# Latent attention of 16 heads of 32: a chunk loop with shared stages is replaced by a stream of heads

## The chip, the cores and the metric

The kernel runs on one core of one Trainium2 chip. The metric is the device time of one launch, in microseconds (us). TensorE multiplies, VectorE and ScalarE read its results out of PSUM, GpSimd splits weights and issues some transfers, SyncE issues the loads. The profile writes PE, DVE, ACT, POOL and SP for them.

## The reference: four layers in a row, of which the last attention matters here

For each of 2 batch entries the kernel runs four attention layers and two MLPs over an activation of 512 rows of 512. All arithmetic is fp32: where a product is written as three matmuls (`mm3`), each operand has been split into a high and a low part (fp32r), and high x high, high x low and low x high are added. The part that changes is the fourth layer, with 512 queries, 1024 context rows and 16 heads of 32:

```
keys   = concat(context[1024, 512], x[512, 512])          # 1536 rows
q      = x @ q_w + q_b                                    # 512 x 512
kv     = keys @ kv_w + kv_b                               # 1536 x 1024, columns of k and v alternate
for each head h of 16:                                    # 32 columns each
    s  = (q_h / 32) @ k_h.T, blocked where the key mask says so     # 512 x 1536
    p  = exp(s - max(s))
    o_h = (p @ v_h) / sum(p)
x3     = x + o @ out_w + out_b
```

## The kernel before

The kernel is a list of stages; every engine runs its part of each stage in program order, with semaphores between engines and a barrier at the end of a stage (L232). One batch entry passes all stages, then the other. The fourth layer is the stage that `narrow("l3", ...)` (L540) emits, behind a stage that transposes x (`Turn`, L269, L280, L295) and before a normalisation (L1977 and on).

`narrow` has a hardware loop over C = 4 chunks of 128 columns, that is 4 heads. Ahead of it GpSimd clears buffers and builds selection matrices (L754 to L781), and only then does SyncE ask for the first weights (`sp.wait_ge(sel_done, ...)`, L733). GpSimd splits the weights (L800, L804). A chunk has three phases, one behind the other:

- Projections and stacks. TensorE multiplies K, V and Q of the chunk (7 jobs of 12 matmuls of 512 columns, L146 to L148), and builds for each of the 4 heads a tile of 98 rows in which the head's high and low parts lie under each other, by multiplying with the selection matrices (L854, L856 for keys, L865, L867 for queries; ScalarE evicts them, L990, L994). V of the chunk is transposed (L846, L980).
- Scores for the maxima. For each head and each 128 queries, 3 matmuls of 512 columns (L886) fill one of two slots of 3 banks, and VectorE takes the maximum of 128x1536 in one instruction with the mask added (L1056). The negated maxima go into 2 rows of the query stack through TensorE (L871) once all four parts of a head are there (L1069, L1072).
- Tiles. For each of 12 key tiles and each of the 4 heads TensorE multiplies the scores again, transposed and with the maximum subtracted (L904), ScalarE takes the exponential (L1008), TensorE multiplies four such tiles with V in fp32 (L916), and VectorE adds them up for the sum of the softmax (L1086); ones times that sum (L932), the reciprocal (L1101) and the product (L1106) end the chunk. The output projection of a chunk (L146 to L148, added at L1115) lies in the next chunk, the last one behind the loop (L1119).

The order is one list for all engines:

```
for r, u in enumerate(order):             # 4 heads
    for lt in range(LT):                  # 4 x 128 queries
        plan.append(("s", r, u, lt))      # scores, maximum
...
for t_ in range(T + 2):                   # 12 key tiles
    for j in range(4):                    # 4 heads
        plan.append(("st", t_, j))        # scores again, exponential
    plan.append(("add", t_))
    ...
    if 1 <= t_ <= T:
        plan.append(("pv", t_ - 1))
```

## Time and profile before

| | us |
|---|---|
| median of 3 runs (4587.53, 4593.94, 4596.66) | 4593.94 |
| the profiled execution, its own time | 4589.6 |
| its span in the profile | 4587.5 |
| the stage `narrow`, first batch entry, from the end of the transposing stage (1762) to its last addition (2178.1) | 416 |
| busy in the whole span: PE, DVE, ACT, POOL | 4056.1, 2695.9, 1991.9, 1156.2 |

The times of the profile are from the span's start. A group of instructions has its busy time, the mean of one in ns, and after the bar the idle time of the engine just ahead of them with what ended it. A fp32 matmul has two records, a fp32r matmul one; a matmul's record is longer than the pitch at which matmuls follow each other. The second batch entry repeats the first: its stage ends its additions at 4461.4.

### The profile page before, as it was taken

The page shows a single profiled execution, that of the slowest core. Times are in us where ns is not written, and L with a number is a line of the kernel's source. Part 1 is how long each engine was busy: PE and PEld are TensorE (multiplying, and loading weights), DVE is VectorE, ACT ScalarE, POOL GpSimd, SP SyncE. Part 2 cuts the span into 40 slices and gives each one's busy share as a digit, 9 for nine tenths or more (in the row PEclk, how much of TensorE's full clock was granted, in tenths as well). Part 3 has the DMA queues.
Part 4 walks back from the last instruction along what each step waited for, and adds up shares of the span by engine and source line. Part 5 has one row for each costly group of instructions (what it writes and reads, how often), then busy time and mean ns, then how long its engine had stood idle before and what let it go on. Part 6 is the DMA issues. An engine that isn't in the chain of part 4 may idle for free.

```text
span 4587.5 us, 59979 instructions
## 1 busy us (share of the span) xinstructions
PE 4056.1 (88%) x21554; PEld 3049.9 (66%) x21554; DVE 2695.9 (59%) x4228; ACT 1991.9 (43%) x3484; POOL 1156.2 (25%) x1228
## 2 busy tenths in 40 slices
PE   6899699997999977898878996999979999779878
PEld 5655488886888865554665554888868888654546
DVE  2588556556556554666425885556565566546664
ACT  2488334434344422554225883344433344225542
POOL 1542213313123223000216422123222232220002
PEclk9999799998999988998889997999989999889989
DMA  1210101101011021000223101011010110210002
GB/s 66 60 38 17 46 26 42 41 18 46 21 42 42 17 62 43 10 2 0 73 74 69 29 17 51 21 42 42 17 47 28 35 42 17 68 38 9 2 12 71
DMA packets 159349, 165.76 MB, mean 36 GB/s; under 512 B 17862, under 2 KB 122507, under 8 KB 159123
## 3 DMA queue, kind: packets, MB, share of 16 engines
q1 hardware_dynamic: 143762, 146.96, 10.7%
q0 software_dynamic: 15360, 15.76, 2.0%
q8 instruction: 145, 2.38, 0.2%
q14 instruction: 82, 0.66, 0.0%
HBM read 144.84 MB, written 2.10 MB: 32 GB/s over the span
## 4 chain that ended last, share of the span: by engine, by line
PE 67%; DVE 13%; issue 7%; ACT 6%; POOL 2%; DVEq 2%; DMA 1%; POOLq 0%; SPq 0%; ACTq 0%
PE ps L146 16%; PE ps L148 15%; PE ps L147 15%; PE ps L1755 4%; PE ps L1369 3%; DVE w_pt_lo L1887 3%; PE ps L904 2%; DVE w_mx L1870 2%; PE ps L1381 2%; PE ps L886 2%; PE ps L916 2%; PE ps L1357 1%; DVE l_pt L1056 1%; POOL g_qs L1239 1%; ACT w_p L1814 1%
## 5 line engine op out<-in xcount | busy, mean ns | idle before, releaser
L1887 DVE TENSOR_TENSOR w_pt_lo<-ps,w_pt_hi 128x512 fp32r<-128x512 f32 x512 | 335.0, 686 | 154.0 <-ACT w_pt_hi L1821 154.0
L1676 POOL CAST w_wo_hi<-w_raw 128x1024 fp32r<-128x1024 f32 x32 | 35.0, 1094 | 1325.5 <-PE ps L148 1325.5
L1821 ACT ACTIVATE w_pt_hi<-ps 128x512 fp32r<-128x512 f32 x512 | 281.3, 596 | 200.6 <-PE ps L1755 200.6
L1494 DVE CUSTOM_DVE_ANT_0 g_units<-ps,g_mask 128x1024 f32<-128x1024 f32 x256 | 311.3, 1218 | 81.2 <-PE ps L1357 81.1
L1870 DVE TENSOR_REDUCE w_mx<-ps 128x1 f32<-128x1024 f32 x256 | 312.1, 1219 | 31.4 <-PE ps L148 29.7
L1755 PE MATMUL ps<-ident,w_p 128*128 128x128 f32 x2048 | 279.0, 275 | 39.7 <-DVE w_pt_lo L1887 39.7
L1369 PE MATMUL ps<-ident,g_units 128*128 128x128 f32 x2048 | 290.7, 283 | 20.4 <-ACT g_turned L1448 18.1
L1440 ACT ACTIVATE g_units<-g_units,g_nmx 128x1024 f32<-128x1024 f32 x256 | 294.6, 1151 | 18.7 <-DVE g_nmx L1494 15.7
L1755 PEld LDWEIGHTS ps<-ident,w_p 128*128 128x128 f32 x2048 | 235.2, 140 | 96.4 <-DVE w_pt_lo L1887 67.0
L1369 PEld LDWEIGHTS ps<-ident,g_units 128*128 128x128 f32 x2048 | 221.2, 142 | 100.1 <-issue 64.2
L148 PE MATMUL ps<-w_wv_hi,CT_lo 128*128 128x256 f32 x1024 | 285.9, 279 | 0.0
L146 PE MATMUL ps<-w_wv_hi,CT_hi 128*128 128x256 f32 x1024 | 285.8, 279 | 0.0
L147 PE MATMUL ps<-w_wv_lo,CT_hi 128*128 128x256 f32 x1024 | 285.8, 279 | 0.0
L1814 ACT ACTIVATE w_p<-ps,w_nm 128x1024 f32<-128x1024 f32 x256 | 281.1, 1098 | 0.0
L1812 ACT ACTIVATE w_ex<-w_xl,w_nm 128x1 f32<-128x1 f32 x256 | 75.5, 295 | 417.7 <-DVE w_nm L1876 417.7
L1846 DVE SCALAR_TENSOR_TENSOR w_k_lo<-ps,cols,w_k_hi 128x512 fp32r<-128x512 f32 x128 | 96.1, 751 | 246.1 <-ACT w_k_hi L1796 246.1
L1056 DVE CUSTOM_DVE_ANT_0 l_pt<-ps,l_mask 128x1536 f32<-128x1536 f32 x128 | 218.0, 1755 | 12.4 <-PE ps L886 10.0
L146 PE MATMUL ps<-CT_hi,w_wk_hi 128*128 128x512 f32 x512 | 204.4, 399 | 20.8 <-DVE w_xk_hl L1834 20.8
L146 PE MATMUL ps<-w_pt_hi,w_v_hi 128*128 128x512 f32 x512 | 217.4, 425 | 0.0
L146 PE MATMUL ps<-w_k_hi,w_q_hi 128*128 128x512 f32 x512 | 208.9, 408 | 0.0
L147 PE MATMUL ps<-CT_lo,w_wk_hi 128*128 128x512 f32 x512 | 202.7, 396 | 0.0
L148 PE MATMUL ps<-CT_hi,w_wk_lo 128*128 128x512 f32 x512 | 202.7, 396 | 0.0
(362 smaller groups left out, 10670.1 us busy)
## 6 DMA issues: line engine op xcount, KB each, us to landing
w_raw<-in_L_xattn_wk SPq DMA_DIRECT2D x32, 512.0 KB, 3.6
w_raw<-in_L_xattn_wq SPq DMA_DIRECT2D x32, 512.0 KB, 3.6
w_raw<-in_L_xattn_wv SPq DMA_DIRECT2D x32, 512.0 KB, 3.8
w_raw<-in_L_xattn_wo SPq DMA_DIRECT2D x32, 512.0 KB, 3.6
mlp_raw<-in_L_xattn_w_fc SPq DMA_DIRECT2D x64, 256.0 KB, 2.8
mlp_raw<-in_L_xattn_mlp_w SPq DMA_DIRECT2D x64, 256.0 KB, 2.8
g_qs<-g_q_hi POOLq DMA_DIRECT2D x256, 32.0 KB, 1.9
ctx_nat<-in_ctx SPq DMA_DIRECT2D x4, 1024.0 KB, 13.2
```

The source lines that it names most:

```text
L146: pe.matmul(o, a[0], b[0], start=start, stop=False, skip_group_check=True)
L147: pe.matmul(o, a[0], b[1], start=False, stop=False, skip_group_check=True)
L148: return pe.matmul(o, a[1], b[0], start=False, stop=stop, skip_group_check=True)
L1056: dve.tensor_tensor_reduce(unused[:, m % s_slots, :].rearrange("p (h w) -> p h w", h=n_hf), ps[:, s0_:s0_ + n_hf, :], madd[:, lt if row_ma ...
L1369: i = pe.transpose(ps[:, T_BANK + h, v * P:(v + 1) * P], units[:, k % U, (4 * h + v) * P:(4 * h + v + 1) * P], ident[:, :])
L1440: act.activation(units[:, k % U, :], units[:, k % U, :], ACT.Exp, bias=nmx[:, k % U:k % U + 1], scale=-1.0, accum_out=z[:, k // 32 % 2, lt ...
L1494: dve.tensor_tensor_reduce(units[:, q % U, :].rearrange("p (h w) -> p h w", h=2), ps[:, 2 * (q % 2):2 * (q % 2) + 2, :], mask[:, q % 4, :] ...
L1755: i = pe.transpose(ps[:, T_BANK + tn % 2, lt * P:(lt + 1) * P], prob[:, u, lt, v * P:(v + 1) * P], ident[:, :])
L1814: act.activation(prob[:, u, lt, :].rearrange("p (h w) -> p h w", h=2), ps[:, S_BANK + 2 * (sn % 2):S_BANK + 2 * (sn % 2) + 2, :], ACT.Exp, ...
L1821: act.activation(pt.h[:, x[2] % 4, :], ps[:, T_BANK + tn % 2, :], ACT.Copy).then_inc(t_hi, 1)
L1870: dve.tensor_reduce(mx[:, u, lt:lt + 1], ps[:, S_BANK + 2 * (sn % 2):S_BANK + 2 * (sn % 2) + 2, :], AX.XY, ALU.max).then_inc(max_own, 1)
L1887: dve.tensor_tensor(pt.l[:, x[2] % 4, :], ps[:, T_BANK + tn % 2, :], as_f32(pt.h[:, x[2] % 4, :]), ALU.subtract).then_inc(t_free, 1)
```

## The change

`latent()` takes the place of `narrow`. It has no loop instruction: the code of all 16 heads is written out, for every engine, in a list of loops n = -1 to 17 of 12 steps j. Loop n multiplies, exponentiates and sums the 12 key tiles of head n (one tile a step), and in the same loop takes the four maxima of head n + 1 (steps 0, 2, 4 and 6). Banks 0 to 2 hold the scores for the maxima, so there is one slot; banks 3 and 4 take the tiles in turn, bank 5 the product with V, banks 6 and 7 a ring of all other products. The pieces:

- K and Q of a chunk are products in the ring, cut into pieces that lie at fixed steps of loops n0+1 to n0+3, where n0 = 0, 4, 8, 12 is the first head of a chunk. V is made for all heads at once, 12 products of 12 matmuls, of which 8 lie ahead of loop -1 and 4 in it; it needs no transpose.
- The stacks are made by transfers from GpSimd's queue (`spread`): 3 copies of 32 rows of 1536 keys (192 KB) and 3 of 32 rows of 512 queries (64 KB) per head, two heads ahead, into one of 3 buffers.
- The mask is a row of the key stack, so that the maximum is a plain reduction of 128x1536.
- The negated maxima become rows 96 to 98 of the query stack by 4 small fp32 matmuls ("m", last step of a loop) and one copy by ScalarE.
- The 4 PV products that share the array are 4 key tiles of one head and not 4 heads; each head's partial products go to `parts` (ScalarE), and a "fold" product adds them up once per chunk.
- The sum of the softmax: VectorE reduces tiles 0 to 5 of a head in one instruction (z, step 7), GpSimd adds tiles 6 to 11 and that sum (6 additions of 128x512), "zq" multiplies ones with it for four heads, and VectorE takes the reciprocal.
- Nothing of GpSimd stands ahead of the weight loads; it makes one rows of the stacks (memsets of 3 rows of 4608 and of 1536) and then splits K's weights. The weights of V are split by ScalarE and VectorE.
- In the stage of the second layer (`grouped`) some semaphores are renamed and shared with the new stage, and their counts moved; its instructions stay.

The core of the diff:

```diff
-        narrow("l3", acc3, 32, 1, NK + NQ, 1.0 / 32, at["qb_3"], at["kb_3"], at["vb_3"], t["L3_xattn_q_w"],
-               t["L3_xattn_kv_w"], None, t["L3_xattn_out_w"], t["L3_xattn_out_b"], False)
+        latent()
...
+            T_BANK_, O_BANK, W_BANK = 3, 5, 6
+            S_AT, PV_AT, TAIL = {0: 0, 2: 1, 4: 2, 6: 3}, {5: 0, 9: 1}, 2
...
+            for c in range(C + 1):
+                n0 = 4 * c
+                if c:
+                    put(("zq", c - 1), [((n0, 7), ())], (n0, 8))
+                    put(("fold", c - 1), [((n0, 9), ())], (n0, 10))
+                if c == C:
+                    for lt in range(LT):
+                        put(("o", c - 1, lt), [((n0 + 1, 2 * lt), ())], (n0 + 1, 2 * lt))
+                elif c:
+                    for lt in range(LT):
+                        late = lt > 1 and c < 3
+                        where = (n0 + 3, (3, 8)[lt - 2]) if late else (n0 + 2, (5, 7, 8, 10)[lt])
+                        put(("o", c - 1, lt), [(where, ())], (where[0], where[1] + 1))
+                if c + 1 < C:
+                    put(("k", c + 1, 0), [((n0 + 1, 3), (0, 1)), ((n0 + 1, 4), (2, 3))], (n0 + 1, 6))
+                    put(("k", c + 1, 1), [((n0 + 1, 7), (0, 1)), ((n0 + 1, 8), (2, 3))], (n0 + 1, 9))
+                    put(("k", c + 1, 2), [((n0 + 1, 10), (0, 1)), ((n0 + 2, 3), (2, 3))], (n0 + 2, 4))
+                    if c == 0:
+                        put(("q", 1), [((0, 3), (0, 1)), ((0, 7), (2,)), ((0, 8), (3,))], (0, 9))
+                    if c + 2 < C:
+                        put(("q", c + 2), [((n0 + 3, 5), (0,)), ((n0 + 3, 7), (1, 2)), ((n0 + 3, 10), (3,))], (n0 + 3, 11))
+            for i, st in enumerate(range(8, KT)):
+                put(("v", st), [((-1, 1 + 2 * i), (0, 1, 2, 3))], (-1, 2 + 2 * i))
+            for n in range(-1, HEADS - 1):
+                put(("m", n + 1), [((n, 11), ())], (n, 11))
+            ring_jobs = [("k", 0, h) for h in range(HF)] + [("q", 0)] + [("v", st) for st in range(8)]
+            for n in range(-1, HEADS + TAIL):
...
+            SPLIT_IN = {0: ("k", 1), 2: ("q", 2), 4: ("k", 2), 5: ("o", 0), 6: ("q", 3), 8: ("k", 3), 9: ("o", 1),
+                        13: ("o", 2), 15: ("o", 3)}
...
+                if ring_at[x] < 2:
+                    return
+                y = ring_jobs[ring_at[x] - 2]
+                if y[0] in "kq":
+                    pe.wait_ge(kq_done, b * KQ + kq_at[y] + 1)
+                elif y[0] == "v":
...
+                if hd >= 3:
+                    pool.wait_ge(st_full, (b * HEADS + hd - 2) * KT)
+                elif hd == 2:
+                    pool.wait_ge(s_full, b * HEADS * LT + 1)
+                pool.wait_ge(kq_done, b * KQ + kq_at["q", c] + 1)
+                pool.wait_ge(kq_done, b * KQ + kq_at["k", c, HF - 1] + 1)
+                rows = slice(u * DH, (u + 1) * DH)
+                for blk in range(3):
+                    at_ = slice(DH * blk, DH * blk + DH)
+                    pool.dma_start(ks[at_, hd % 3, :], (kd.h, kd.l, kd.h)[blk][rows, :]).then_inc(head_ready[hd % 2], 16)
+                    pool.dma_start(qs[at_, hd % 3, :], (qd.h, qd.h, qd.l)[blk][rows, c % 2, :]
+                                   ).then_inc(head_ready[hd % 2], 16)
...
+            def pool_z(pool, b, hd, part):
+                n, u = b * HEADS + hd, hd % U
+                for i in (range(3), range(3, 6))[part]:
+                    if i == 0:
+                        if hd // U:
+                            ring_wait(pool, b, ("zq", hd // U - 1))
+                        pool.wait_ge(e_done, n * KT + HALF + 2)
+                        pool.tensor_tensor(zs[:, u, :], pt[:, HALF + 1, :], pt[:, HALF + 2, :], ALU.add).then_inc(z_pool, 1)
+                        continue
+                    if i < 5:
+                        pool.wait_ge(e_done, n * KT + HALF + 2 + i)
+                        more = pt[:, HALF + 2 + i, :]
+                    else:
+                        pool.wait_ge(z_dve, n + 1)
+                        more = pt[:, HALF, :]
+                    pool.wait_ge(z_pool, n * 6 + i)
+                    pool.tensor_tensor(zs[:, u, :], zs[:, u, :], more, ALU.add).then_inc(z_pool, 1)
...
+                for n in range(HEADS + 1):
+                    if n:
+                        pool_z(pool, b, n - 1, 0)
+                    if n + 2 < HEADS and (n + 2) % U:
+                        spread(pool, b, n + 2)
+                    if n:
+                        pool_z(pool, b, n - 1, 1)
+                    if n == 0:
+                        split_raw(pool, b, ("q", 1))
+                    if n in SPLIT_IN:
+                        split_raw(pool, b, SPLIT_IN[n])
+                    if n + 2 < HEADS and (n + 2) % U == 0:
+                        spread(pool, b, n + 2)
+                barrier(pool, done, b)
...
+                elif x[0] == "v":
+                    if x[1] == 0:
+                        pe.wait_ge(wv_done, (b + 1) * KC)
+                    for k in ks_of:
+                        i = mm3(pe, ring(x), lines_of(k, x[1]), wv[:, k, :], k == 0, k == KC - 1)
+                elif x[0] == "m":
+                    pe.wait_ge(max_done, b * HEADS + x[1] + 1)
+                    for lt in range(LT):
+                        i = pe.matmul(ring(x)[96:100, lt * P:(lt + 1) * P], as_f32(nmx[:, x[1] % 2, lt, :]), ident[:, :],
+                                      start=True, stop=True, skip_group_check=True)
...
+                for n in range(-1, HEADS + TAIL):
+                    for j in range(KT):
+                        if j in S_AT and n + 1 < HEADS:
+                            hd, lt = n + 1, S_AT[j]
+                            if lt == 0:
+                                pe.wait_ge(head_ready[hd % 2], (b * (HEADS // 2) + hd // 2 + 1) * 6 * 16)
+                            upto(pe, s_free, (b * HEADS + hd) * LT + lt)
+                            for h in range(HF):
+                                i = pe.matmul(ps[:, h, :], qs[0:KS, hd % 3, lt * P:(lt + 1) * P],
+                                              ks[0:KS, hd % 3, h * 512:(h + 1) * 512],
+                                              start=True, stop=True, skip_group_check=True)
+                            i.then_inc(s_full, 1)
+                        if j == 1 and 0 <= n - 1 < HEADS:
+                            pe_pv(pe, b, n - 1, 2)
+                        if 0 <= n < HEADS:
+                            g = (b * HEADS + n) * KT + j
+                            if j == 0:
+                                pe.wait_ge(rows_done, b * HEADS + n + 1)
+                                if n == 0:
+                                    for i_ in range(2):
+                                        pe.wait_ge(v_out[i_], (b + 1) * (KT // 2))
+                            upto(pe, e_done, g - 1)
+                            pe.matmul(ps[:, T_BANK_ + g % 2, :], ks[0:KM, n % 3, j * P:(j + 1) * P], qs[0:KM, n % 3, :],
+                                      start=True, stop=True, skip_group_check=True).then_inc(st_full, 1)
+                            if j in PV_AT:
+                                pe_pv(pe, b, n, PV_AT[j])
+                        for x, ks_of in slices.get((n, j), []):
+                            pe_ring(pe, b, x, ks_of)
+                barrier(pe, done, b)
...
+                for n in range(-1, HEADS + TAIL):
+                    for j in range(KT):
+                        if 0 <= n < HEADS:
+                            m = b * HEADS + n
+                            act.wait_ge(st_full, m * KT + j + 1)
+                            if n:
+                                act.wait_ge(pv_done, (m - 1) * 3 + j // 4 + 1)
+                                if j < HALF:
+                                    act.wait_ge(z_dve, m)
+                                else:
+                                    act.wait_ge(z_pool, (m - 1) * 6 + max(j - HALF, 1))
+                            act.activation(pt[:, tile_at(j), :], ps[:, T_BANK_ + (m * KT + j) % 2, :], ACT.Exp,
+                                           bias=zero_col[:, :], scale=SCALE).then_inc(e_done, 1)
+                        if j == 2 and 0 <= n - 1 < HEADS:
+                            hd = n - 1
+                            act.wait_ge(pv_done, (b * HEADS + hd + 1) * 3)
+                            if hd % U == 0 and hd:
+                                ring_wait(act, b, ("fold", hd // U - 1))
+                            act.activation(parts[:, hd % U, :], ps[:, O_BANK, :], ACT.Copy).then_inc(o_free, 1)
+                        for x in evicts.get((n, j), []):
...
+                elif x[0] == "zq":
+                    ring_wait(dve, b, x)
+                    dve.reciprocal(rzb[:, :], ring(x)).then_inc(rzb_done, 1)
+                elif x[0] == "fold":
+                    ring_wait(dve, b, x)
+                    dve.wait_ge(rzb_done, g + 1)
+                    if x[1]:
+                        ring_wait(dve, b, ("o", x[1] - 1, LT - 1))
+                    dve.tensor_tensor(a32[:, :], ring(x), rzb[:, :], ALU.mult).then_inc(a32_done, 1)
+                    dve.wait_ge(att_hi, g + 1)
+                    dve.scalar_tensor_tensor(out=att.l[:, :], in0=a32[:, :], scalar=cols[:, c_bv + x[1]:c_bv + x[1] + 1],
+                                             in1=as_f32(att.h[:, :]), op0=ALU.add, op1=ALU.subtract).then_inc(att_done, 1)
+                elif x[0] == "o":
+                    ring_wait(dve, b, x)
+                    dve.tensor_tensor(acc3[:, x[2], :], ring(x), acc3[:, x[2], :], ALU.add).then_inc(o_added, 1)
...
+            def dve_max(dve, b, hd, lt):
+                n = b * HEADS + hd
+                dve.wait_ge(s_full, n * LT + lt + 1)
+                dve.tensor_reduce(mx[:, hd % 2, lt:lt + 1], ps[:, 0:HF, :], AX.XY, ALU.max).then_inc(s_free, 1)
+                if lt == LT - 1:
+                    if hd >= 2:
+                        ring_wait(dve, b, ("m", hd - 2))
+                    dve.wait_ge(s_free, (n + 1) * LT)
+                    dve.tensor_scalar(nmx[:, hd % 2, :, 1], mx[:, hd % 2, :], -1.0, None, ALU.mult).then_inc(max_hi, 1)
+                    dve.wait_ge(max_hi, n + 1)
+                    dve.scalar_tensor_tensor(out=nmx[:, hd % 2, :, 2], in0=mx[:, hd % 2, :], scalar=-1.0,
+                                             in1=as_f32(nmx[:, hd % 2, :, 1]), op0=ALU.mult,
+                                             op1=ALU.subtract).then_inc(max_done, 1)
...
+                for n in range(-1, HEADS + TAIL):
+                    for j in range(KT):
+                        if j in S_AT and n + 1 < HEADS:
+                            dve_max(dve, b, n + 1, S_AT[j])
+                        if j == 7 and 0 <= n < HEADS:
+                            m = b * HEADS + n
+                            dve.wait_ge(e_done, m * KT + HALF)
+                            upto(dve, z_pool, m * 6)
+                            dve.tensor_reduce(pt[:, HALF, :], pt[:, 0:HALF, :].rearrange("p s n -> p n s"), AX.X,
+                                              ALU.add).then_inc(z_dve, 1)
+                        for x in evicts.get((n, j), []):
+                            dve_ring(dve, b, x)
```

The instructions that a "k", "q" or "o" product causes are the same as before: ScalarE evicts the high part of K or Q, VectorE the low part, and VectorE adds "o" to the accumulator. A product may start only when the product two places ahead of it in the ring's order has been evicted (`ring_turn`).

## Rows read from the trace of the kernel before

**Rows 1.** Windows: span, busy time (count) of PE, PEld, DVE, ACT, POOL; granted clock; DMA.
```profile
1763.00:1778.50 15.50, 0.00 (x0) 0.00 (x0) 2.97 (x7) 0.00 (x0) 10.43 (x30) 0.50 0.22 68
1806.00:1838.80 32.80, 26.22 (x108) 18.91 (x108) 30.42 (x40) 11.23 (x18) 8.03 (x12) 0.95 0.11 33
1838.80:1874.50 35.70, 34.48 (x175) 13.38 (x175) 23.04 (x40) 28.93 (x49) 0.00 (x0) 0.90 0.00 1
...
1874.60:1970.50 95.90, 84.77 (x381) 50.33 (x382) 61.81 (x88) 51.42 (x84) 8.01 (x12) 0.95 0.04 11
```

**Rows 2.** Chain of waits, first chunk: start, us, what.
```profile
1770.89 3.52 DMA l_raw_kv<-in_L_xattn_kv_w
...
1779.22 0.79 PE ps L146
...
1852.78 0.99 PE ps L916 x8
```

**Rows 3.** Timeline, scores and maxima: start, us, instruction, idle before.
```profile
1807.46 0.85 PE L886 MATMUL ps<-l_ks,l_qs 96*128 96x512 f32 x3
...
1808.50 1.76 DVE L1056 CUSTOM_DVE_ANT_0 l_pt<-ps,l_mask 128x1536 f32<-128x1536 f32 x1
...
1810.32 0.96 PE L886 MATMUL ps<-l_ks,l_qs 96*128 96x512 f32 x3 [0.38 <-DVE l_mx L1056]
```

**Rows 4.** Groups of DVE, whole span.
```profile
L1870 DVE TENSOR_REDUCE w_mx<-ps 128x1 f32<-128x1024 f32 x256 | 312.1, 1219 | 31.4 <-PE ps L148 29.7
L1056 DVE CUSTOM_DVE_ANT_0 l_pt<-ps,l_mask 128x1536 f32<-128x1536 f32 x128 | 218.0, 1755 | 12.4 <-PE ps L886 10.0
L1086 DVE TENSOR_TENSOR l_zt<-l_zt,l_pt 128x512 f32<-128x512 f32 x192 | 117.9, 687 | 9.5 <-ACT l_pt L1008 9.5
L1101 DVE RECIPROCAL l_zt<-ps 128x512 f32<-128x512 f32 x8 | 26.9, 3358 | 9.5 <-PE ps L932 9.5
L1072 DVE SCALAR_TENSOR_TENSOR l_nmx<-l_mx,l_nmx 128x4 fp32r<-128x4 f32 x32 | 5.4, 168 | 1.1
L1108 DVE SCALAR_TENSOR_TENSOR l_att_lo<-l_zt,cols,l_att_hi 128x512 fp32r<-128x512 f32 x8 | 6.0, 752 | 9.3 <-ACT l_att_hi L1018 9.3
```

**Rows 5.** Groups of POOL, whole span.
```profile
L1239 POOL DMA_DIRECT2D g_qs<-g_q_hi x256 | 130.1, 536 | 57.1 <-DVE g_q_lo L1471 57.1
L1688 POOL TENSOR_TENSOR w_row<-w_row,w_raw 128x512 f32<-128x512 f32 x64 | 82.4, 1287 | 9.4 <-issue 0.4
L1272 POOL MEMSET g_vd<- 128x3072 f32 x2 | 5.3, 2664 | 0.0
```

**Rows 6.** DMA issues: KB each, median us to landing.
```profile
g_qs<-g_q_hi POOLq DMA_DIRECT2D x256, 32.0 KB, 1.9
l_raw_kv<-in_L_xattn_kv_w SPq DMA_DIRECT2D x8, 512.0 KB, 3.5
```

**Rows 7.** Timeline: ACT in the tiles; PE products and small transposes.
```profile
1847.49 9.36 ACT L1008 ACTIVATE l_pt<-ps,l_mcol 128x512 f32<-128x512 f32 x16 [1.14 <-PE ps L904]
...
1878.44 0.39 PE L148 MATMUL ps<-CT_hi,l_wkv_lo 128*128 128x512 f32 x1
1878.67 0.39 PE L146 MATMUL ps<-CT_hi,l_wkv_hi 128*128 128x512 f32 x1
...
3202.29 1.03 PE L1755 MATMUL ps<-ident,w_p 128*128 128x128 f32 x8
```

**Rows 8.** Timeline, a VectorE and a GpSimd instruction that overlap.
```profile
1735.14 0.69 DVE L2129 TENSOR_TENSOR mlp_g_lo<-mlp_g,mlp_g_hi 128x512 fp32r<-128x512 f32 x1
1736.44 1.29 POOL L2069 TENSOR_TENSOR mlp_w_lo<-mlp_raw,mlp_w_hi 128x512 fp32r<-128x512 f32 x1
1736.62 1.67 DVE L2129 TENSOR_TENSOR mlp_g_lo<-mlp_g,mlp_g_hi 128x512 fp32r<-128x512 f32 x1
```

**Rows 9.** Timeline, the end of the stage.
```profile
2164.53 3.36 DVE L1101 RECIPROCAL l_zt<-ps 128x512 f32<-128x512 f32 x1 [1.19 <-PE ps L932]
...
2175.62 2.48 DVE L1119 TENSOR_TENSOR acc<-ps,acc 128x512 f32<-128x512 f32 x4 [5.10 <-PE ps L148]
```

824 lines of the change are left out of this document (272 added, 552 removed).

## Prediction, made before the changed kernel was run

> **What bounds the kernel now.** I read the windows first, by chunk. The fourth layer's stage takes 416 us of each batch entry, and a chunk of four heads takes 95.9 us, in which PE is busy 84.8, DVE 61.8, ACT 51.4 and POOL 8.0 [rows 1]. No engine is full (PE's records overlap, so 84.8 overstates it): a matmul of 512 columns has a record of 0.39 us and follows its neighbour after 0.23 us [rows 7]. So the phases stand in line: in the first chunk 16 maxima fill 32.8 us, of which DVE is busy 30.4; 48 tiles fill 35.7 us [rows 1], which ACT's exponentials pace at 9.36/16 = 0.585 us [rows 7]; the rest of the 95.9, 27 us, is projections and stacks on PE. The chain of waits agrees: PE, one maximum, the tiles with 0.99 us for four PV products [rows 2]. Ahead of the first chunk PE stands idle until 1779.2, waiting for selections, then weights, then their split; the transposing stage was over at 1762 [rows 1, 2]. The end of the stage is again a chain: reciprocal, att, four output products at the low clock level, additions [rows 9].
>
> **The change, part by part, for one batch entry.** DVE does the maxima of the next head while ACT exponentiates this one, so I cost a loop by its tightest chain.
>
> *Up to loop 0.* POOL starts at 1756.6 as before, now with memsets of 4608 and 1536 columns: 2.66 us for 3072 [rows 5] gives 4.0 + 1.4, small ones and drains 0.6; the split of K's weights is some 2.1, of which the low part is an operation of two inputs like the 1.29 in [rows 5]. PE begins at 1765.0 and not 1779.2. Covered: the load of K, issued at 1756.6, lands after 3.5 to 5 us [rows 6]. Then 48 matmuls of K and Q at 0.23 us, plus 1.4 for the cold start (the first seven went at 0.43 before), 12.4 us; eight V products, 96 x 0.23 = 22.0: 1799.4. V's eviction and the start of the accumulator (4 x 0.67) delay the first maximum to 1803.0. In loop -1 each maximum alternates with a V product: 2.75 + 0.7 = 3.45 us. The last maximum ends at 1814.6, its rows and "m" (eight records like those of four transposes, 1.03 us [rows 7]) at 1816.2, and the first maximum of loop 0 starts at **1817.3**.
>
> *A plain loop.* One slot instead of two means that PE may write the next scores only when the maximum is out. From PE's first score matmul to DVE's start 1.04 us pass, and 0.1 from DVE's end to PE [rows 3]. A reduction of 1536 is 1.75 us (a plain reduction of 1024, 1219 ns, costs what the masked one of 1024 does, and the masked one of 1536 is 1755) [rows 4]. Three times 2.89 and once 1.75 is 10.4. Behind it DVE has two small instructions (0.17 each, with their waits 0.45 [rows 4]) and z, a reduction of 3072 columns. No row has it: by the slope of the maxima, (1755 - 1219)/512 = 1.05 ns a column, it is 3.4; by the two-input addition of 512, 687 ns [rows 4], it would be 4.1; the reciprocal's 6.6 ns a column would give 20, for a different operation. I take 3.4, since it is a reduction. Sum **14.3 us**. ACT needs 12 x 0.585 + 0.6 + 0.6 = 8.2 and PE 12 + 12 matmuls, three PV groups of 0.99 and "m": 9.5 us without ring products, so both are under it. ACT may not overwrite tiles before z has read them, but z ends the loop, and PE has two tiles in hand.
>
> *What sticks out of it.* (a) "zq" and "fold", loops 4, 8, 12: reciprocal 3.36, product 0.69, ACT's att 0.9 with its signal, att_lo 0.75 [rows 4]. They lie behind z in DVE's order: 5.8 each, 17.4. Behind DVE's wait for att stand the next head's maxima; ACT's last exponential stands behind it too. (b) K in loops 1, 5, 9: three half products behind the last scores (4.1 us of PE), and "m" must wait until DVE has evicted K's second product, which stands behind z: that is at 16.4, then "m" 1.0 and 1.04 to the next maximum, 18.4 in all, 4.1 more each, 12.3. (c) Q's low part 0.75 in loops 0 and 3; in loop 7 "m" waits for it two places back in the ring, 3.5. Together 5.0. (d) Output additions of 0.69: those at steps 4 hide in a gap of the maxima, those behind step 6 don't: 1.4 in loops 6 and 10, 0.7 in loop 11; in loop 14 "m" waits for the third, 3.7. Together 7.2. (e) Loop 15 has no maxima: 12 exponentials and 0.6, 7.6 us. Sum: 15 x 14.3 + 17.4 + 12.3 + 5.0 + 7.2 + 7.6 = **264 us**; the last exponential ends at 2081.3.
>
> *The end.* GpSimd's last three additions follow the last exponential, 1.29 each [rows 5], with the backlog of the first three 5.4; "zq" 1.2, reciprocal 3.4, product 0.8, att 0.9, att_lo 0.9, then products and additions as before, 4.9 at the low level and 0.9: 18.6. The stage ends at 2099.9 where it ended at 2178.1 [rows 9]: **78 us less**, 156 for both entries. The second entry has the same rows.
>
> *Costed at nothing.* GpSimd per head: six additions of 1.29 and six issues of 0.54 make 11.0, and nine weight splits of 2 us over 16 loops 1.2 more; the cover is the loop of 16.5 us on average. ACT waits for its additions only from step 6 of the next loop. Uncovered, it would cost its excess over 16.5 per loop. The issue is priced for 32 KB; the new ones are 192 and 64 KB. Below: the same 0.54, if it goes by the count of a transfer's rows. Above: by bytes, 3.2 and 1.1. I take 0.54. Landing: 32 KB take 1.9 us and 512 KB 3.5 [rows 6]; the slope between them is 3.3 ns a KB, so the 768 KB of a head flow in 2.6 us at best, and in 12.9 at the rate that 32 KB per issue of 0.536 would give. Other heads have a loop for it, but the heads 4, 8 and 12 are spread only when K is evicted, at 8.4 of loops 2, 6 and 10, and needed when these end, at 14.3 to 15.7: landed at 8.4 + 3.2 + 2.3 = 13.9 or, at the other bound, 8.4 + 12.9 + 1.9 = 23.2. That is 0 to 8 us three times; I take 0, since the old transfers show no sign of a full queue. SyncE's loads have their loops. The sums of the second stage's semaphores cost nothing: its instructions are the same.
>
> The trace shows a port at work between the two engines: VectorE's addition of two SBUF tensors, else 0.69, took 1.67 while GpSimd's ran 1.29 [rows 8]. In `latent` only att_lo and V's weight splits read two SBUF tensors on DVE: 1.0 x 3 on the chain, 6 us for both entries, inside my range. The Trainium skill, "SBUF — State Buffer", section "Who interferes with whom", says that such an instruction contends with a GpSimd one that reads SBUF, and that a `tensor_reduce` never does on trn2; the row agrees with the first half, and none here shows the second. By the opposite rule z would wait for additions, up to 1.3 a loop, 40 us.
>
> **Rivals.**
> 1. *The gaps are filled and DVE's own work sets the pace.* DVE has 60 x 1.75 + 16 x 3.9 + the rest, about 200 us. For: DVE has always something behind it. Against: its order is fixed, and a maximum can't start before its scores. 64 us less per entry: 4310 us; half of it, 4374.
> 2. *z is slow.* At twice a column's time (strided by 2 KB, no row has that) it adds 3.4 x 32 = 109: 4546.
> 3. *Late stacks and more waits of the ring than I counted*, 2 us a loop: 64, 4501.
> 4. *The other side: GpSimd sets the pace.* If an issue costs by bytes, a head costs 7.7 + 3 x 3.2 + 3 x 1.1 + 1.2 = 21.8 us, 16 x 21.8 = 349, 85 more than 264, so 4607, slower. It decides above 16.5 us a head and turns the sign above 264/16 + 78/16 = 21.4. For: no row prices a large issue. Against: nothing but that the count of rows in a transfer stays near the old ones' (32 against 16), which is why I give it little.
>
> **The numbers.** 4589.6 - 156 = 4433.6 for the profiled execution; its median stands 4.3 above, so **4438 us**. Chances: the sum as built, with its bounds, 0.72; rival 1 0.08; rival 2 0.07; rival 3 beyond the range 0.06; rival 4 0.04; a change without effect, since PE's work or its clock binds in some way that I don't see, 0.03. Below, half of rival 1 (-65); above, z by the two-input price (+22), late stacks (3 x 8 x 2 = +48, of which I take half, 24) and 1 us of signals a loop (+32), 4516: **4375 to 4520**. The runs before spread over 9 us, so 0.2% (9 us) is about what can be told. Faster by more 0.93, within 0.02, slower 0.05.
>
> **What would show it.** The first K product near 1765; maxima at a pitch of 2.9 us with PE's score matmuls waiting for DVE; z at 3.3 to 3.4; plain loops of 14.3, loops 4, 8, 12 near 20 with an idle DVE only in front of att_lo, loops 1, 5, 9 near 18 with "m" late; GpSimd's issues near 0.54 and GpSimd idle a quarter of the time; the stage near 338 us where it took 416. The prediction is wrong if GpSimd has no idle time, if PE waits for transfers at step 0 of a loop, or if ACT waits for z instead of DVE for scores.

## The result: 20 us faster, where 156 were forecast

The changed kernel takes 4574.1 us (median of 9 runs, 4567.8 to 4586.7) where the kernel before takes 4593.9 (9 runs, 4587.5 to 4597.6): ratio 0.9965 [0.9955, 0.9975], faster by 0.35%. The forecast was 4438, its range 4375 to 4520. The profiled execution has a span of 4570.6 us.

The stage of the first entry ends at 2171.8 and not at 2099.9 as forecast; before it ended at 2178.1 [rows 9]. Counted from the end of the transposing stage, the stage takes 410.2 and 409.8 us in the two entries, where it took 416.1 and 415.5: 12 us less together, where 156 were forecast. The rest of the 20 lies in stretches whose instructions are the same, which differ from execution to execution by as much. The groups of the changed kernel's page and of its whole span (busy, mean ns | idle before, what ended it) answer to [rows 4] and [rows 5]:

```profile
L1774 DVE TENSOR_REDUCE h_mx<-ps 128x1 f32<-128x1536 f32 x128 | 225.1, 1758 | 177.6 <-PE ps L1666 177.4
L1565 POOL TENSOR_TENSOR h_zs<-h_zs,h_pt 128x512 f32<-128x512 f32 x160 | 204.2, 1276 | 54.6 <-ACT h_pt L1729 36.1
...
h_ks<-h_k_hi POOLq DMA_DIRECT2D x64, 192.0 KB, 2.9
```

Inside the loops of the first entry (1821.4 to 2147), the groups:

```profile
L1774 DVE TENSOR_REDUCE h_mx<-ps 128x1 f32<-128x1536 f32 x60 | 105.5, 1758 | 83.2 <-PE ps L1666 83.2
L1811 DVE TENSOR_REDUCE h_pt<-h_pt 128x512 f32<-128x3072 f32 x15 | 83.5, 5563 | 0.0
...
L1624 PE MATMUL ps<-ident,h_nmx 128*4 128x128 f32 x120 | 20.6, 329 | 34.3 <-DVE h_rzb L1757 21.8 <-DVE h_k_lo L1750 7.3 <-DVE h_q_lo L1750 4.6
L1545 POOL DMA_DIRECT2D h_ks<-h_k_hi x26 | 13.4, 515 | 26.6 <-DVE h_k_lo L1750 18.7 <-PE ps L1680 7.9
...
L1779 DVE TENSOR_SCALAR h_nmx<-h_mx 128x4 fp32r<-128x4 f32 x15 | 13.0, 865 | 1.5
```

The waits in the same stretch (total us, times, longest):

```profile
ACT h_pt L1729 <- PE ps L1680: 117.9, 97, 4.8
...
DVE h_mx L1774 <- PE ps L1666: 83.2, 53, 3.5
...
ACT h_pt L1729 <- DVE h_pt L1811: 22.1, 7, 4.2
```

Maxima (1.76) and issues (0.52 for 192 KB, landed after 2.9) are as forecast, and GpSimd rests. But z, L1811, takes 5.56 us and not 3.4, and ScalarE waits for it: 22.1 us, beside 83.2 in which VectorE waits for scores. The prediction had named it as a sign of being wrong if ScalarE waited for z instead of that; here both waits stand. Loop 1 on VectorE's timeline, with TensorE's "m" as the last row (start, us, instruction, idle before), takes 24.1 us from its first maximum to the next loop's, where the forecast has 18.4:

```profile
1839.09 1.78 DVE L1774 TENSOR_REDUCE h_mx<-ps 128x1 f32<-128x1536 f32 x1
...
1842.62 1.76 DVE L1774 TENSOR_REDUCE h_mx<-ps 128x1 f32<-128x1536 f32 x1 [1.74 <-PE ps L1666]
1847.16 1.76 DVE L1774 TENSOR_REDUCE h_mx<-ps 128x1 f32<-128x1536 f32 x1 [2.79 <-PE ps L1666]
1850.91 1.76 DVE L1774 TENSOR_REDUCE h_mx<-ps 128x1 f32<-128x1536 f32 x1 [1.99 <-PE ps L1666]
1852.77 0.17 DVE L1779 TENSOR_SCALAR h_nmx<-h_mx 128x4 fp32r<-128x4 f32 x1
...
1853.72 5.63 DVE L1811 TENSOR_REDUCE h_pt<-h_pt 128x512 f32<-128x3072 f32 x1
1859.28 0.74 DVE L1750 SCALAR_TENSOR_TENSOR h_k_lo<-ps,cols,h_k_hi 128x512 fp32r<-128x512 f32 x1
...
1860.07 1.51 PE L1624 MATMUL ps<-ident,h_nmx 128*4 128x128 f32 x8 [2.45 <-DVE h_k_lo L1750]
```

The gaps in front of the maxima are 1.7 to 2.8 us where 1.14 was forecast. Two things are open, then: how much z's length explains, and what the wider gaps are.

### The profile page after: what moved, and what is told of

The parts are those of the page before. It is cut to its first block and busy times, and to the rows that moved or that the text cites. A ratio compares the mean times of both kernels' runs of the same rounds, so it can differ in the third digit from the quotient of the medians.

```text
span 4570.6 us, 56795 instructions
## 1 busy us (share of the span) xinstructions
PE 3990.3 (87%) x21178; PEld 2985.6 (65%) x21178; DVE 2715.4 (59%) x3858; ACT 1905.4 (42%) x3326; POOL 1466.8 (32%) x1512
## 3 DMA queue, kind: packets, MB, share of 16 engines
q1 hardware_dynamic: 142166, 150.10, 10.7%
## 5 line engine op out<-in xcount | busy, mean ns | idle before, releaser
L1729 ACT ACTIVATE h_pt<-ps,zero_col 128x512 f32<-128x512 f32 x384 | 253.7, 686 | 284.6 <-PE ps L1680 241.9
L1774 DVE TENSOR_REDUCE h_mx<-ps 128x1 f32<-128x1536 f32 x128 | 225.1, 1758 | 177.6 <-PE ps L1666 177.4
L1565 POOL TENSOR_TENSOR h_zs<-h_zs,h_pt 128x512 f32<-128x512 f32 x160 | 204.2, 1276 | 54.6 <-ACT h_pt L1729 36.1
```

The lines of the kernel that those rows point to most:

```text
L1729: act.activation(pt[:, tile_at(j), :], ps[:, T_BANK_ + (m * KT + j) % 2, :], ACT.Exp, bias=zero_col[:, :], scale=SCALE).then_inc(e_done, 1)
```

## Experiments

All times are medians; "before" was run beside each set and stood at 4591.5 to 4593.2. The edits of the first set are made to the changed kernel; the later sets say what they stand on.

A whole run holds some 3755 us that no edit touches, and between the profiled executions of all kernels here this part differs by 12 us (3750.6 to 3762.7). So for edits worth 10 us or less the length of the changed stage itself says more than the median of the run. It is counted from the last instruction of the transposing stage on VectorE to the last addition to the accumulator:

| | first entry, us | second entry, us |
|---|---|---|
| before | 416.1 | 415.5 |
| changed kernel | 410.2 | 409.8 |
| e1 (z in memory order) | 368.0 | 365.8 |
| e2 (five additions a column wide) | 411.3 | 400.9 |
| e3 (zq ahead of z) | 417.0 | 412.9 |
| e4 (z in the gaps) | 357.4 | 357.2 |
| e9 (on e1, one product) | 372.1 | 375.9 |
| e10 (on e1, additions a column wide) | 359.8 | 363.2 |
| e13 (on e1, filled) | 371.5 | 371.0 |
| e17 (on e1, K early) | 367.3 | 366.7 |
| e18 (on e4, K early) | 356.9 | 357.2 |

**z itself.** My theory (A) is that z's access, six numbers 2 KB apart for each column, is what makes it long, and that this is most of the missing time. Rival B: GpSimd's additions are what the loops wait for. Rival E: the reciprocal's place behind z is.

```diff
-  pt[:, 0:HALF, :].rearrange("p s n -> p n s"), AX.X,
+  pt[:, 0:HALF, :].rearrange("p s n -> p (s n)").rearrange("p (n s) -> p n s", s=HALF), AX.X,
```

> z reads the same 3072 columns in the order in which they lie in memory, so that it adds up other elements than the reference asks for (the sums of the softmax are wrong); nothing else changes. Theory A, the step of 2 KB from one element to the next makes z slow (5.58 us where 3.4 was forecast): z takes 3.2 to 3.5 us and the kernel loses about 32 x 2.1 = 67 us, to 4507. Theory B, z is slow because GpSimd's additions run beside it: z stays at 5.6 and the time at 4574. Theory C, z is slow in itself but the loops hang on the maxima and PE's waits: z takes 3.4 and the time falls by less than 30 us.

Measured: 4488.2 us (4 runs), ratio to before 0.9775 [0.9759, 0.9792], 86 us less than the changed kernel. z's group in its whole span:

```profile
L1811 DVE TENSOR_REDUCE h_pt<-h_pt 128x512 f32<-128x3072 f32 x32 | 107.1, 3347 | 14.6 <-ACT h_pt L1729 14.6
```

The same 3072 numbers, read in memory order, take 3.35 us and not 5.56. Theory A holds. 32 times 2.2 are 71 of the 86 us.

```diff
-  pool.tensor_tensor(zs[:, u, :], zs[:, u, :], more, ALU.add).then_inc(z_pool, 1)
+  pool.tensor_tensor(zs[:, u, 0:1], zs[:, u, 0:1], more[:, 0:1], ALU.add).then_inc(z_pool, 1)
```

> Five of GpSimd's six additions per head are done on one column of 512 only (so the sums of the softmax leave out most of tiles 8 to 11 and of z); all signals stay. Theory A: z stays at 5.6 us and the time hardly moves; only the small negation ahead of z, 1.09 us where it is 0.17 when GpSimd rests, gets short: 0.9 us in some 24 loops, 4550. Theory B: z falls below 4 us and the time to 4510 or less. Theory D, GpSimd's late sums hold ACT's exponentials or the reciprocal at the end: the stage's end shortens by 3 to 5 us for each batch entry besides.

Measured: 4571.1 (9 runs), 0.9957 [0.9944, 0.9970], 3 us less than the changed kernel. Rival B falls: z stays long though five of GpSimd's six additions are a column wide. Theory D holds: from the last exponential to the reciprocal it takes 3.7 and 2.0 us in the two entries, where it took 7.3 in the changed kernel. The negation stays at 0.83 us on average, since the addition that is left whole is the first of a head.

```profile
L1811 DVE TENSOR_REDUCE h_pt<-h_pt 128x512 f32<-128x3072 f32 x32 | 176.3, 5509 | 17.1 <-ACT h_pt L1729 17.1
L1565 POOL TENSOR_TENSOR h_zs<-h_zs,h_pt 128x1 f32<-128x1 f32 x160 | 30.9, 193 | 114.6 <-ACT h_pt L1729 80.2 <-DVE h_pt L1811 22.7 <-POOL h_zs L1565 0.2
```

```diff
-  put(("zq", c - 1), [((n0, 7), ())], (n0, 8))
+  put(("zq", c - 1), [((n0, 5), ())], (n0, 6))
```

> The product zq and the reciprocal of loops 4, 8 and 12 lie ahead of z in DVE's order, so that the product m, which waits for the reciprocal two places back in the ring, need not wait for z as well; the result is the reference's. Theory E, the wait of m (7.3 us in each of these loops) is what costs, since PE cools down in it and the next head's tiles start late: 2 to 5 us less in each of six loops, 4545 to 4562. Theory F, DVE's own sum of work sets these loops, and the order of its pieces is of no account: 4574 within 5 us.

Measured: 4588.5 (10 runs), 0.9993 [0.9984, 1.0003], 14 us more. "m" is no longer late, but the rows that it makes are: ScalarE's copy of them stands behind its att, which now waits for a product behind z. In loop 4 the copy comes at 1922.7, 7 us after "m", and PE waits for it:

```profile
1915.57 1.04 PE L1624 MATMUL ps<-ident,h_nmx 128*4 128x128 f32 x8 [1.91 <-DVE h_rzb L1757]
...
1920.64 0.69 DVE L1763 TENSOR_TENSOR h_a<-ps,h_rzb 128x512 f32<-128x512 f32 x1
...
1922.68 0.59 ACT L1705 ACTIVATE h_qs<-ps 3x512 fp32r<-3x512 f32 x1
...
1923.33 0.80 PE L1680 MATMUL ps<-h_qs,h_ks 99*128 99x512 f32 x1 [5.82 <-ACT h_qs L1705]
```

So a wait was moved, not removed. The last of this set computes everything; z is five additions in a buffer of its own:

```diff
-  if j == 7 and 0 <= n < HEADS:
-      ...tensor_reduce(pt[:, HALF, :], pt[:, 0:HALF, :]...)
+  for i in {3: (1,), 5: (2, 3), 7: (4, 5)}.get(j, ()) if 0 <= n < HEADS else ():
+      m = b * HEADS + n
+      dve.wait_ge(e_done, m * KT + i + 1)
...
+      dve.tensor_tensor(zd[:, m % 2, :], pt[:, 0, :] if i == 1 else zd[:, m % 2, :], pt[:, i, :],
+                        ALU.add).then_inc(z_own, 1)
```

> z is five additions of 128x512 into a buffer of its own instead of one reduction of 3072: one behind the second maximum, two behind the third, two behind the fourth; ACT's exponential of a tile waits only for that tile's addition; the result is the reference's. If the gaps between the maxima (1.05 us each) take up three of the additions and 1.4 us stay behind the fourth: 4.2 us less for each loop, 4574 - 32 x 4.2 = 4440. If the additions, with two SBUF inputs each, contend with GpSimd's: each takes up to 1.3 us longer, and the gain is 0 to 60 us, 4515 to 4574.

Measured: 4475.4 (4 runs), 0.9753 [0.9737, 0.9770]: 99 us less than the changed kernel and, with e8 below (4474.8), the fastest of all that compute the whole result. Three of its five additions lie between the maxima and two behind the fourth. They cost more beside GpSimd's: 0.96 us on average over the first entry where one alone takes 0.69, and GpSimd's 1.44 where it was 1.28.

```profile
L1815 DVE TENSOR_TENSOR h_zd<-h_zd,h_pt 128x512 f32<-128x512 f32 x64 | 61.3, 958 | 3.5
L1566 POOL TENSOR_TENSOR h_zs<-h_zs,h_pt 128x512 f32<-128x512 f32 x64 | 92.3, 1442 | 10.4 <-ACT h_pt L1730 3.1
```

**What is left with z at its forecast length.** e1 stands 50 us above the forecast. The next set is on top of e1.

```diff
-  dve.tensor_reduce(mx[:, hd % 2, lt:lt + 1], ps[:, 0:HF, :], AX.XY, ALU.max)
+  dve.tensor_reduce(mx[:, hd % 2, lt:lt + 1], ps[:, HF - 1:HF, :], AX.XY, ALU.max)
```

> On top of e1 (z in memory order, sums of other elements). The maxima read only the last 512 of their 1536 score columns, so that a maximum takes about 0.68 us and not 1.76; the scores are all still computed; the exponentials subtract the maximum of those 512 alone. Left to explain: e1 is at 4488, the forecast was 4438. Theory F (the rest sits in the chain maximum, next scores, next maximum, the time is DVE's): four maxima less 1.07 each on the path are 4.3 us a loop, 64 an entry, so about 4488 - 128 = 4360. Theory G (PE's order sets the pace of a loop: scores stand behind tile products that wait for exponentials): the gaps in front of the maxima grow by what the maxima lose, and the time falls by less than 40 us.

Measured: 4414.1, 0.9614 [0.9597, 0.9630]: 74 us less than e1, between the two theories (128, and under 40). A maximum takes 0.69 and not 1.76, 136 us less in all, and the wait in front of the maxima grows from 161.8 to 228.5: half of what VectorE saves, PE's order takes back. The edit also shortened something that it was not meant to: the negation (L1779) takes 175 ns on average where it took 793, 20 us less in all, so the 74 us are not the maxima's alone.

```profile
L1774 DVE TENSOR_REDUCE h_mx<-ps 128x1 f32<-128x512 f32 x128 | 88.5, 691 | 228.9 <-PE ps L1666 228.5
```

```diff
-  dve.tensor_scalar(nmx[:, hd % 2, :, 1], mx[:, hd % 2, :], -1.0, None, ALU.mult)
+  dve.scalar_tensor_tensor(out=nmx[:, hd % 2, :, 1], in0=mx[:, hd % 2, :], scalar=-1.0,
+                           in1=as_f32(nmx[:, hd % 2, :, 0]), op0=ALU.mult, op1=ALU.mult)
```

> On top of e1. The negation of four numbers per row, ahead of z, takes 0.80 us on average and up to 1.3 while GpSimd adds; its low part, an instruction with two inputs on as many numbers, takes 0.23. The negation is written in the two-input form as well (times -1, times ones that stand in the same buffer). Theory H (the one-input form shuts itself and GpSimd out of a shared port, and its wait is on the path): it falls to some 0.2, 0.6 less in each of 15 loops, 9 an entry, about 4488 - 18 = 4470. Rival: the second instruction would have waited for the same thing, or the wait was hidden: no change.

Measured: 4487.6, no change, but the edit didn't remove what it was to remove: the negation takes 817 ns on average in the whole span (793 in e1).

```profile
L1779 DVE SCALAR_TENSOR_TENSOR h_nmx<-h_mx,h_nmx 128x4 fp32r<-128x4 f32 x32 | 26.1, 817 | 3.1
```

```diff
-  put(("fold", c - 1), [((n0, 9), ())], (n0, 10))
+  put(("fold", c - 1), [((4 * c + 1, 0), ())], (4 * c + 1, 1))
```

(for loops 4, 8 and 12; the last fold stays where it is.)

> On top of e1. In loops 4, 8 and 12 the job fold is moved from step 9 to step 0 of the next loop, so that the rows' stack m is the first job after zq in the ring of two slots and takes the slot beside the reciprocal's, instead of waiting for it. PE's waits for the reciprocal in front of m are 15.1 us per entry in e1. Theory I (that wait is on the path): loops 4, 8 and 12 go from about 22 to 18.5, less what the product and att cost behind the next loop's first maximum (1.5): some 7 an entry, 14 in all, 4474. Rival: fold's own chain (product, att, att_lo) then delays maxima of the next loop by as much, no change.

Measured: 4486.8, no change: the rival. Loops 4, 8 and 12 fall from 22.7, 21.7 and 22.4 to 19.1, 19.9 and 19.1 as theory I has it, and loops 5, 9 and 13 rise from 18.2, 18.8 and 14.9 to 21.5, 21.5 and 20.0. VectorE stands in front of att_lo with the second maximum behind it:

```profile
1905.62 0.68 DVE L1766 TENSOR_TENSOR h_a<-ps,h_rzb 128x512 f32<-128x512 f32 x1
1909.30 0.97 DVE L1768 SCALAR_TENSOR_TENSOR h_att_lo<-h_a,cols,h_att_hi 128x512 fp32r<-128x512 f32 x1 [3.00 <-ACT h_att_hi L1712]
1910.19 1.75 DVE L1777 TENSOR_REDUCE h_mx<-ps 128x1 f32<-128x1536 f32 x1
```

Both edits together on e4:

> e4 (z as five additions of 512 columns between the maxima; computes what the reference does) with the two edits of e6 and e7 together. If H and I hold and add up: 4475 - 18 - 14 = 4443. If the additions between the maxima already hide the negation's wait, half of it: 4460. If neither holds: 4475.

Measured: 4474.8, as e4.

**PE's products, its clock, and the places in the order.** The next set, again on e1:

```diff
-  i = mm3(pe, ring(x), wk[:, k, :], keys_of(k, x[2]), k == 0, k == KC - 1)
+  i = (mm1 if x[1] else mm3)(pe, ring(x), wk[:, k, :], keys_of(k, x[2]), k == 0, k == KC - 1)
```

(and so for Q and the output; mm1 is the product of the high parts.)

> On top of e1. The products of K and Q of the later chunks and of the output are made with their high parts alone, one matmul where there are three, so their low parts are left out of the results. PE has 72 + 24 + 32 = 128 matmuls less in an entry, 29 us at 0.23, nearly all of which stand in PE's order between the scores of two maxima. Theory G (the products stand between one maximum and the next and add to the pitch, which I had priced as hidden): two matmuls of three less at each such place, some 0.5 to 0.9 us at about 20 places of an entry, 10 to 20 us, so about 4488 - 30 = 4458. Rival: they run while DVE works, and the pitch stays: 4485.

Measured: 4506.7, 0.9804 [0.9785, 0.9823]: 18 us *slower* than e1 with 128 matmuls less in an entry. The windows 1821 to 2090 of e1 (first) and of this kernel show that the granted clock falls from 0.90 to 0.86.

```profile
1821.00:2090.00 269.00, 224.58 (x1026) 115.90 (x1028) 191.28 (x133) 136.99 (x217) 161.09 (x178) 0.90 0.20 46
```

```profile
1821.00:2090.00 269.00, 211.20 (x899) 97.14 (x898) 189.31 (x129) 136.32 (x216) 158.12 (x176) 0.86 0.21 45
```

The mean of a score matmul in this stretch goes from 470 to 487 ns, that of "m" from 303 to 340. Loop 0 shows how: with a third of Q's matmuls in front of it, PE waits 0.91 us for the maximum, and the scores behind that wait take 1.65 us (second row, e9) where they take 0.96 in e1 (first row).

```profile
1820.41 0.96 PE L1666 MATMUL ps<-h_ks,h_qs 97*128 97x512 f32 x3
...
1825.55 1.65 PE L1669 MATMUL ps<-h_ks,h_qs 97*128 97x512 f32 x3 [0.91 <-DVE h_mx L1777]
```

GpSimd's additions as in e2, on e1:

> On top of e1. Five of GpSimd's six additions of a head work on one column, so the sums leave out most of tiles 8 to 11 and of z's result. In e6 the negation in front of z took 1.1 to 1.3 us in the two-input form as well, while the loops in which GpSimd rested show 0.17. Theory H2 (whatever its form, VectorE's first small instruction waits for the end of GpSimd's running addition, and that is on the path): 0.6 to 0.9 in each of 15 loops, 9 to 14 an entry, about 4488 - 22 = 4466. Rival (hidden, as e6 suggests of small things): 4486.

Measured: 4482.3, 6 us less. The one addition that I left whole is the one that the negation meets, so its mean is still 792 ns, and e10 says nothing on H2. What it gained lies at the stage's end: from the last exponential to the reciprocal it takes 2.0 us in both entries where e1 takes 7.3, since GpSimd's last additions are short. The two ends together are 10.7 us shorter, which is all that the two stages lose. Both edits:

> e9 and e10 together. If G and H2 are both right and are what the forecast left out, the time comes to the forecast's 4438 within 10. If they overlap or neither holds, it stays above 4460, and something else makes up the rest.

Measured: 4496.4, above 4460: as in e9, what G was to gain does not reach the time.

A layout that lets z read in line and still sum the right elements:

```diff
+  def tile(st):
+      if st >= HALF:
+          return pt[:, st + 1, :]
+      return pt[:, 0:HALF, :].rearrange("p s n -> p (s n)").rearrange("p (n s) -> p n s", s=HALF)[:, :, st]
```

> The first six tiles of exponentials lie column by column in memory, six numbers of one column side by side, so that z reads in memory order and still sums the right elements; it computes what the reference does. In exchange ACT writes each of these tiles with a stride of 24 bytes, and PE reads them so as the moving side of the product with V. If writes and PE's reads don't mind the stride: as e1, 4488. If ACT pays as DVE did (1.7 times its 0.585 a tile, 0.4 more for six tiles, 2.4 a loop, 78 for both entries, ACT has room for about half): 4520. If PE's reads are slow as well: near after, 4574.

Measured: 4523.5, 0.9843 [0.9824, 0.9862]: the time of the middle case, though the expectation's third case, slow reads by PE, came as well. ScalarE's exponentials, half of them written with a stride of 24 bytes, go from 689 to 935 ns on average (1.16 to 1.20 us for a strided one that stands alone, 0.69 for a plain one), and the records of PE's products with V from 669 to 869: four products that share the array take 1.97 to 2.02 us where they read strided tiles and 1.06 where they don't. The granted clock of the stretch 1821 to 2090 is 0.94, higher than e1's 0.90, so it is not the clock. The stride costs wherever it stands.

The loss in e9 made the clock the next suspect. PE got matmuls that nobody reads, written behind the last maximum into the score banks:

```diff
+  more = {10: 2, 11: 5 + (12 if n % U == 0 and n else 0)}.get(j, 0) if 0 <= n < HEADS - 1 else 0
+  if more:
+      pe.wait_ge(s_free, (b * HEADS + n + 2) * LT)
+      for i_ in range(more):
+          pe.matmul(ps[:, i_ % HF, :], qs[0:KS, (n + 1) % 3, 0:P], ks[0:KS, (n + 1) % 3, 0:512], ...)
```

> On top of e1. PE gets matmuls that nobody reads, 512 columns each, into the score banks after their last maximum: two at step 10 and five at step 11 of a loop, twelve more in loops 4, 8 and 12, where the stack m waits 5 us for the reciprocal; the outputs are those of e1. Theory J (PE's waits lower its clock, and the instructions behind a wait, the stack m at 1.87 where it is 1.04 and scores at 1.65 where they are 0.96, stand between maxima): the granted clock of the loops rises from 0.90 and the time falls by 10 to 20 us, to about 4473, although PE has some 160 matmuls more in an entry. Rival (PE's own work is what is on the path): seven matmuls, 1.6 us in a loop, of which some lie in front of m: slower, 4490 to 4530.

> The same filling on top of e4 (z as five additions, computes what the reference does). Theory J: from 4475 to about 4462. Rival: slower, since the additions end at step 7 and nothing covers the seven matmuls in front of m: 4480 to 4510.

> On top of e1, sixteen such matmuls in loops 4, 8 and 12 alone, in the 5 us for which m waits for the reciprocal: 3.7 us of work inside the wait. Theory J, if the waits for the reciprocal are what cools PE: those three loops go from 21.7 to 22.7 down to 20.2, m takes 1.04 and not 1.87, 5 us an entry, 4478. Rival: no change, 4488.

> The filling of e13 on top of the changed kernel itself (z slow, as it is; computes what the reference does). Theory J: its clock in the loops is 0.87, lower than e1's, so it has more to win: 20 to 30 us, to about 4550. Rival: no change or slower, 4575 to 4610.

Measured: 4500.3 (12 more than e1), 4490.3 (15 more than e4), 4487.7 (as e1), 4571.7 (2 less than the changed kernel, whose range reaches over both). The clock did rise; the same window in e13:

```profile
1821.00:2090.00 269.00, 245.93 (x1153) 136.69 (x1153) 188.26 (x129) 136.84 (x215) 158.82 (x176) 0.96 0.20 46
```

"m" falls from 303 to 273 ns a matmul, the scores from 470 to 450; but loops 6 and 10 still take 17.5 us, and the filling makes loops 1, 5 and 9 longer (18.2 to 19.6 in loop 1). Theory J falls as the explanation of the 50 us: the clock moves single loops by 1 to 2 us, and what buys it costs as much. The two stages of e13 are 8.7 us longer together than those of e1.

Last, two evictions of K moved ahead of what they waited behind, on e1 and on e4:

```diff
-  put(("k", c + 1, 1), [((n0 + 1, 7), (0, 1)), ((n0 + 1, 8), (2, 3))], (n0 + 1, 9))
-  put(("k", c + 1, 2), [((n0 + 1, 10), (0, 1)), ((n0 + 2, 3), (2, 3))], (n0 + 2, 4))
+  put(("k", c + 1, 1), [((n0 + 1, 5), (0, 1)), ((n0 + 1, 6), (2, 3))], (n0 + 1, 6))
+  put(("k", c + 1, 2), [((n0 + 1, 10), (0, 1)), ((n0 + 2, 3), (2, 3))], (n0 + 2, 3))
```

> On top of e1. Two places of K's work in the order of a loop: the second half product of a chunk is made at steps 5 and 6 and evicted at 6, ahead of z, not at 7, 8 and 9 behind it; the third is evicted at step 3, ahead of the maximum at step 4, not at 4 behind it. Theory K (what is left of the 50 us are waits of PE for VectorE's place in the order: in loops 1, 5, 9 the stack m waits for K's low part behind z; in loops 6 and 10 an output product waits for K's low part behind a maximum and holds back the next scores, a gap of 4.17 where 2.81 is undisturbed): loops 6 and 10 lose 1.4, loops 1, 5 and 9 lose 1 to 2, 6 to 9 us an entry, 4488 - 15 = 4473. Rival: the earlier eviction waits for ACT and for the heads that still have to be copied out of K's buffer and holds z back as long: 4488 or slower.

> The same on top of e4 (computes what the reference does). By theory K: 4475 - 15 = 4460, by the rival 4475 or slower.

Measured: 4498.4 (5 runs) and 4481.6 (5 runs), 10 and 6 us slower by the medians. The stages themselves are as long as those of e1 and e4 (734.0 against 733.7 us for both entries, 714.1 against 714.6), so the extra time lies where the edit changes nothing: the edit is worth nothing either way, and theory K's 15 us do not come. Theory K is right in loops 6 and 10 (17.5 to 16.4) and wrong in 1, 5 and 9 (18.2, 18.2, 18.8 to 19.1, 19.8, 19.8), by another mechanism than the rival's: between the third and the fourth scores PE now has two half products of K (twelve matmuls at 0.23), the tiles and a PV group, without a pause, so that the fourth maximum of loop 1 waits 3.39:

```profile
1842.35 1.76 DVE L1774 TENSOR_REDUCE h_mx<-ps 128x1 f32<-128x1536 f32 x1 [1.05 <-PE ps L1666]
...
1842.38 0.40 PE L146 MATMUL ps<-CT_hi,h_wk_hi 128*128 128x512 f32 x1
...
1846.14 0.39 PE L147 MATMUL ps<-CT_lo,h_wk_hi 128*128 128x512 f32 x1
...
1846.60 0.87 PE L1666 MATMUL ps<-h_ks,h_qs 97*128 97x512 f32 x3
...
1847.50 1.76 DVE L1774 TENSOR_REDUCE h_mx<-ps 128x1 f32<-128x1536 f32 x1 [3.39 <-PE ps L1666]
```

## Why the prediction failed, step by step

**What held.** VectorE's order sets the pace; maxima of 1.76 at a pitch of 2.81 where nothing stands between (2.89 forecast); reciprocal 3.36; issues at 0.5 whatever their bytes; the first product of K at 1764.2 (forecast 1765.0); GpSimd busy 168 of the 326 us of the loops; rival 4, the other side, did not come. In e1 the way from the last exponential to the stage's end is 18.5 and 19.3 us (the forecast has 18.6; its terms, added again, give 18.4). That e1's first maximum of loop 0 is at 1815.8 where 1817.3 was forecast is luck: its stage begins 3.3 us earlier than the one the forecast started from, and counted from there it takes 57.2 us and not 55.3. Loops 1, 5 and 9 of e1 (18.2, 18.2, 18.8; forecast 18.4) are partly luck too: in loop 1 the three pitches sum to 9.4 and not 8.7, and what follows the fourth maximum takes 8.9 and not 9.7.

**The step that failed: the price of z.** "By the slope of the maxima ... it is 3.4 ... I take 3.4, since it is a reduction." The maxima read in memory order; z reads with a stride of 2 KB. It took 5.56, 1.81 ns a column, above both the 3.4 and the 4.1 between which the base case was bounded. Rival 2 named exactly this mechanism, priced it at 6.8 a piece and 4546, and I gave it 7 in 100, because no row showed a strided reduction. That was no reason: the rows that set the low bound had another access pattern, so they were no bound for this one. The same edit's cost is 86 us of the 136 missed, by e1; 71 of them are z's length itself, the rest follows from it: ScalarE waits for z (22.1 us an entry; 2.6 in e1's loops), so tile products and the scores behind them come later. The 15 are a remainder, not measured one by one.

**The other 50.** By the medians e1 is 50 us over the forecast. By the stages of its profiled execution it is 58: 368.0 and 365.8 us where the forecast has 337.9. (The forecast's median stood 4.3 above its profiled execution, e1's stands 1.8 below.) The first entry's 30 are: 1.9 up to loop 0; loops 0 to 13 take 260.5 where the forecast sums to 238.4, 22.1 more; from loop 14's first maximum to the last exponential 6.1 more; the end 0.1 less.

Of the 22.1, 11.9 lie in the 42 pitches between the maxima of a head (133.3 us; forecast 42 x 2.89), and 10.2 behind the fourth maximum (127.2 us; forecast 117.0). An undisturbed pitch is 2.81, 3.4 us in all better than forecast; the wider ones cost 15.2. In ten of them, 9.4 us, the scores or the products with V run at TensorE's low level (three scores in 1.48 to 1.65 us, four products with V in 1.44 to 1.94, else 0.96 and 1.06). In six, 5.8 us, they run at the high level and PE's other work is what widens them. The second entry has 7.1 and 6.6. The forecast had put both at nothing, since I took PE's other work as hidden by the maxima and its clock as high. That holds for total time, not for its place: PE takes its instructions in order, so whatever stands between two scores, and whatever that waits for, can add to the pitch. The timeline of e6 (z and loops as in e1), loops 9 and 10:

```profile
1982.80 1.76 DVE L1774 TENSOR_REDUCE h_mx<-ps 128x1 f32<-128x1536 f32 x1 [1.22 <-PE ps L1666]
...
1983.12 1.94 PE L1650 MATMUL ps<-h_pt,h_vd 128*32 128x512 f32 x8
...
1986.32 1.76 DVE L1774 TENSOR_REDUCE h_mx<-ps 128x1 f32<-128x1536 f32 x1 [1.76 <-PE ps L1666]
1989.13 1.76 DVE L1774 TENSOR_REDUCE h_mx<-ps 128x1 f32<-128x1536 f32 x1 [1.06 <-PE ps L1666]
...
1990.87 1.06 PE L1650 MATMUL ps<-h_pt,h_vd 128*32 128x512 f32 x8
...
1992.86 1.76 DVE L1774 TENSOR_REDUCE h_mx<-ps 128x1 f32<-128x1536 f32 x1 [1.97 <-PE ps L1666]
...
2009.00 0.74 DVE L1750 SCALAR_TENSOR_TENSOR h_k_lo<-ps,cols,h_k_hi 128x512 fp32r<-128x512 f32 x1
...
2009.79 0.50 PE L146 MATMUL ps<-h_wo_hi,h_att_hi 128*128 128x512 f32 x1 [1.06 <-DVE h_k_lo L1750]
...
2011.49 1.76 DVE L1774 TENSOR_REDUCE h_mx<-ps 128x1 f32<-128x1536 f32 x1 [1.76 <-PE ps L1666]
2013.36 1.27 DVE L1779 SCALAR_TENSOR_TENSOR h_nmx<-h_mx,h_nmx 128x4 fp32r<-128x4 f32 x1
```

Loop 9's gaps are 1.76, 1.06 and 1.97. The first is the clock's: PE has waited 5 us for the reciprocal, and its products with V take 1.94 us where they take 1.06 later in the loop. The second has a half product of K (six matmuls) between the scores and costs nothing: one such product is hidden, as forecast. The third has a half product and the products with V, and these together are not. In loop 10 an output product waits for K's low part, which stands behind a maximum, and the fourth scores stand behind that product. e17 took this wait away and the loop lost 1.1 us. e9 took two matmuls of three out of these places: the pitches widened by PE's work fell from 5.8 to 2.6 us in the first entry and from 6.6 to 2.2 in the second, and those at the low level rose from 9.4 to 11.6 and from 7.1 to 14.6. So theory G's mechanism is there, worth 3 to 4 us an entry, and the clock took back more.

**A stack came late.** "I take 0" for the stacks of heads 4, 8 and 12: head 4's is late. PE waits for its last transfer at the start of loop 3, 2.35 us in the first entry of e1, 1.23 in its second, and 1.23 in the first of the changed kernel, where z covers it. In e1's first entry the three pitches that follow are 4.29, 3.50 and 4.90. No experiment separates this from the rest.

```profile
1864.85 1.65 PE L1666 MATMUL ps<-h_ks,h_qs 97*128 97x512 f32 x3 [2.35 <-DMA h_qs<-h_q_lo]
```

**The negation**, priced at 0.17, takes 0.8 on average: in ten of the 14 loops it (in one its low part) takes 0.9 to 1.1 us more, 9.6 together, which is the size of the 10.2 that lie behind the fourth maximum. In loops 0, 3, 6, 10, 11 and 13, 5.8 of the 9.6, VectorE has no idle time from the fourth maximum to the next loop's first, which is why I put it on the path. It is long where GpSimd's first addition of a head has just begun, and ends with it; it is 0.17 where it comes first. Loop 0 in e1, and in e5, whose short maxima bring it ahead of the addition:

```profile
1825.82 1.29 POOL L1556 TENSOR_TENSOR h_zs<-h_pt 128x512 f32<-128x512 f32 x1 [17.20 <-ACT h_pt L1729]
1826.03 1.11 DVE L1779 TENSOR_SCALAR h_nmx<-h_mx 128x4 fp32r<-128x4 f32 x1
```

```profile
1824.04 0.17 DVE L1779 TENSOR_SCALAR h_nmx<-h_mx 128x4 fp32r<-128x4 f32 x1
...
1824.90 1.29 POOL L1556 TENSOR_TENSOR h_zs<-h_pt 128x512 f32<-128x512 f32 x1 [13.08 <-ACT h_pt L1729]
```

What makes it long is shown so; neither e6 nor e10 shortened it, and e5 changed the maxima with it, so what it costs the whole run is read from timelines and not from an experiment. My bound for the port named only att_lo and the weight splits. The Trainium skill, "SBUF — State Buffer", section "Who interferes with whom", lists `tensor_scalar` among the operations that can take the shared ports, where their operands allow it, next to instructions with two SBUF inputs; the two forms at 0.79 and 0.82 us agree. That a `tensor_reduce` never contends also agrees: z in memory order takes 3.35 us both beside whole additions (e1) and where five of six are a column wide (e10).

**The clock.** I had priced the loops at the high level. In the changed kernel's loops the granted clock is 0.87 in the first entry and 0.85 in the second; behind PE's waits "m" takes 1.5 to 1.9 us and three scores 1.65 (high level 1.04 and 0.96). e9 shows that it counts, 18 us lost with less work; e13 to e16 show that raising it by filler matmuls buys nothing net. So the 22.1 us split, by timeline, into 9.4 at the low level, 5.8 of PE's order, 10.2 behind the fourth maximum (about the negation's 9.6), less 3.4 for the better pitch. What each would give if it alone were taken away stays open.

**The result's size in one line**: 136 us missed = 86 for z and what follows from it (shown) + 50 for the clock, the negation, places in PE's order and a late stack (each seen, their shares read from one timeline and not separated by experiments).

## What to carry to other kernels

A row prices an instruction only if its access pattern is the same: here the stride of a reduction cost 1.7 times the row's figure, 86 us. When a loop alternates between two engines, "hidden" must be asked for each place in the other engine's order, not for its total: sum what stands between the two products that alternate, and what each of those waits for. Moving a wait along an in-order engine (e3, e7, e17) returned it at the next instruction each time; taking work off VectorE's z, or putting it in the gaps (e4), paid. And an edit worth less than 10 us of a 4500 us run is judged by the stage that it changes: e17 looked 10 us slower and its stages were the same.

## What the runs showed of the hardware

- A VectorE reduction of 3072 float32 numbers of a partition: 3.35 us in memory order (e1), 5.56 with an inner stride of 2 KB. The Trainium skill, "SBUF — State Buffer", in a note of the section "Door 1: The DMA port swizzle", says that accesses which cross to another 16-byte line pay a penalty; these runs agree.
- A stride of 24 bytes costs on ScalarE's writes (1.16 to 1.20 us a tile, plain 0.69) and on PE's moving side (four products that share the array 1.97 to 2.02 us, plain 1.06), both in e12.
- A VectorE instruction of 128x4 that starts 0.2 us behind a GpSimd addition of 128x512 ends with it, after 1.11 us; alone it takes 0.17 (e1, e5).
- With 128 matmuls an entry less, TensorE's granted clock fell from 0.90 to 0.86 in the loops (1821 to 2090) and the kernel became 18 us slower (e9).
- GpSimd's issue of a 192 KB transfer takes 0.52 us, as one of 32 KB (0.54 [rows 5]); six times the bytes cost it nothing.
